# The order of waits and fills at the ends of attention, in the coded tiles and in the linear attention's first head

### What is the reference?

```python
# 1. causal softmax attention, 32 query heads, 8 key/value heads, head size 128
q, k, v = x @ w_q, x @ w_k, x @ w_v
probs = softmax(where(causal, q @ k.T * 128 ** -0.5, -inf))
x = layernorm(x + (probs @ v) @ w_o)
# 2. MLP with coded weights: each weight row is 64 codes into a codebook of 8192 rows of 8 floats
Wg, Wu, Wd = (codebook[idx].reshape(idx.shape[0], -1) for idx in (idx_gate, idx_up, idx_down))
x = layernorm(x + (silu(x @ Wg.T) * (x @ Wu.T)) @ Wd.T)          # inner width 1376
# 3. linear attention, 32 heads: q, k, v = silu(x @ qkv_w.T); scores decay with distance
attn = ((q @ k.T) * decay) @ v
x = layernorm(x + (sigmoid(x @ gate_w.T) * norm_w * rms_normed(attn)) @ out_w.T)
# 4. MLP with integer weights and one scale for each matrix
x = layernorm(x + (silu(x @ Wg.T) * (x @ Wu.T)) @ Wd.T)
```

### What was edited?

The diff puts work into another order; it adds and removes no product. Seven places change. (1) The first K weights are split into high and low parts between the two halves of x instead of after them, the first K product waits for half of x only, and the load of the later codes is issued behind the first weights. (2) In the first group, for heads 1 to 3, the third transpose comes ahead of the exponentials. (3) In the last group one O product moves behind the last PV, and the third transpose of step 6 comes ahead too. (4) The first two products of a coded tile wait for the banks that they overwrite and no longer for all of the masks. (5) From tile 2 on, VectorE adds the first four down products to `acc` before the tile's first round, and the low parts of the inner values come behind them. (6) The first one-hot of tile 1 is made before the second half of tile 0. (7) In the linear attention's first head one copy of ScalarE, one addition of VectorE and the `memset` and decay of GpSimd come earlier.

```diff
@@ -95,19 +95,22 @@
         end[7] += [("W", "q", 3)]
+    if last:
+        fills[6] = [("O", 0, 1)]
     for s in range(8):
         f = fills[s]
+        turn_first = s == 7 or (first and 1 <= s < 4) or (last and s == 6)
         plan.append(("S", s))
...
         plan += f[:1]
-        if s == 7:
+        if turn_first:
             plan.append(("T", s - 1, 2))
...
             plan.append(("PV", s - 1, 0))
-            if s < 7:
+            if not turn_first:
                 plan.append(("T", s - 1, 2))
@@ -115,6 +118,8 @@
         plan += f[2:]
+        if last and s == 7:
+            plan.append(("O", 0, 2))
         plan += end[s]
@@ -303,6 +308,7 @@
                         low(i)
+                    early["first lows"](e)
                 if turn and not split_turns:
@@ -325,6 +331,8 @@
                         highs(e, half)
+                    if not normalise and half == 0:
+                        early["first highs"](e)
 
@@ -409,8 +417,6 @@
             e.dma_start(acc[:], x.rearrange("(t p) d -> p t d", p=P)).then_inc(x_loaded, 16)
-            if "B" in phases:
-                e.dma_start(codes_at[:, 1:FT, :, :].bitcast(I32), idx[:, 1:FT, :, :]).then_inc(idx_loaded, 16)
 
@@ -522,6 +528,8 @@
                     load(k, 0)
+                if "B" in phases:
+                    e.dma_start(codes_at[:, 1:FT, :, :].bitcast(I32), idx[:, 1:FT, :, :]).then_inc(idx_loaded, 16)
 
@@ -571,6 +579,8 @@
                                 e.wait_ge(unit_out, base["unit"] + u - 2)
+                            if k == "K" and first:
+                                e.wait_ge(x0_ready, (item[1] + 1) * TILES // 2)
                             if k == "K" and item[1] == 0:
@@ -628,25 +638,26 @@
 
-                e.wait_ge(x0_ready, TILES)
                 groups(e, run)
...
 
+            def a_weights_high(e, k, g, part):
+                e.wait_ge(w_loaded[k], (g + 1) * 16)
+                if not (isinstance(g, int) and g == 0):
+                    if k == "k":
+                        e.wait_ge(unit_made, cnt.base(g - 1, "unit") + 2)
+                    if k == "v":
+                        e.wait_ge(unit_made, cnt.base(g - 1, "unit") + 5)
+                    if k == "q":
+                        e.wait_ge(unit_made, cnt.base(g, "unit") - 4)
+                    if k == "o":
+                        e.wait_ge(unit_made, cnt.base(g, "unit") + 15)
+                e.activation(w_part(w_hi[k], k, part), w_part(stage[k], k, part), ACT.Copy
+                             ).then_inc(w_hi_done[k], 1)
+
+            early["first highs"] = lambda e: a_weights_high(e, "k", 0, 0)
+
             def a_scalar(e):
-                def prep(k, g, part):
-                    e.wait_ge(w_loaded[k], (g + 1) * 16)
-                    if not (isinstance(g, int) and g == 0):
-                        if k == "k":
-                            e.wait_ge(unit_made, cnt.base(g - 1, "unit") + 2)
-                        if k == "v":
-                            e.wait_ge(unit_made, cnt.base(g - 1, "unit") + 5)
-                        if k == "q":
-                            e.wait_ge(unit_made, cnt.base(g, "unit") - 4)
-                        if k == "o":
-                            e.wait_ge(unit_made, cnt.base(g, "unit") + 15)
-                    e.activation(w_part(w_hi[k], k, part), w_part(stage[k], k, part), ACT.Copy
-                                 ).then_inc(w_hi_done[k], 1)
-
                 def run(g, first, last, tail=False):
@@ -700,20 +711,22 @@
                         elif k == "W":
-                            prep(item[1], g if item[1] == "o" else g + 1, item[2])
-
-                for k in "kqv":
+                            a_weights_high(e, item[1], g if item[1] == "o" else g + 1, item[2])
+
+                for k in "qv":
                     for part in range(W_PARTS[k]):
-                        prep(k, 0, part)
+                        a_weights_high(e, k, 0, part)
                 groups(e, run)
...
 
+            def a_weights_low(e, k, g, part):
+                e.wait_ge(w_hi_done[k], g * W_PARTS[k] + part + 1)
+                e.tensor_tensor(w_part(w_lo[k], k, part), w_part(stage[k], k, part),
+                                w_part(w_hi[k], k, part).bitcast(F32), ALU.subtract).then_inc(w_ready[k], 1)
+
+            early["first lows"] = lambda e: a_weights_low(e, "k", 0, 0)
+
             def a_vector(e):
-                def prep(k, g, part):
-                    e.wait_ge(w_hi_done[k], g * W_PARTS[k] + part + 1)
-                    e.tensor_tensor(w_part(w_lo[k], k, part), w_part(stage[k], k, part),
-                                    w_part(w_hi[k], k, part).bitcast(F32), ALU.subtract).then_inc(w_ready[k], 1)
-
                 def run(g, first, last, tail=False):
@@ -790,12 +803,12 @@
                         elif k == "W":
-                            prep(item[1], g if item[1] == "o" else g + 1, item[2])
+                            a_weights_low(e, item[1], g if item[1] == "o" else g + 1, item[2])
 
                 e.wait_ge(consts_ready, 1)
-                for k in "kqv":
+                for k in "qv":
                     for part in range(W_PARTS[k]):
-                        prep(k, 0, part)
+                        a_weights_low(e, k, 0, part)
                 groups(e, run)
@@ -1063,6 +1076,8 @@
 
+                            e.wait_ge(pick["masked"], t * ROUNDS + rounds(t) - (0 if is_int(t, FT - 1) else 3 - 2 * k))
+                        if coded and half and k:
                             e.wait_ge(pick["masked"], t * ROUNDS + rounds(t))
@@ -1195,9 +1210,11 @@
                         part(2, t, par, P)
+                        if is_int(t, 0):
+                            spread_copies(1, range(1))
                     silu(t, par, m, 1)
                     high(t, par, m, 0)
-                    if nxt and coded:
+                    if nxt and coded and not is_int(t, 0):
                         spread_copies(nxt[0], range(1))
@@ -1344,14 +1361,18 @@
                     for p in range(2):
-                        if not is_int(t, 0):
+                        if not (is_int(t, 0) or is_int(t, 1) and p == 0):
                             hot(e, t, p)
-                        if lows is not None:
-                            lows(p)
+                        if late(t, 2):
+                            for i in range(1 + 2 * p):
+                                add_tile(e, t - 2, p + i)
+                    if lows is not None:
+                        lows(0)
+                        lows(1)
                     if is_int(t, 0):
...
                     for q in range(rounds(t)):
-                        if late(t, 2) and q < TILES:
+                        if late(t, 2) and TILES // 2 <= q < TILES:
                             add_tile(e, t - 2, q)
@@ -1384,6 +1405,8 @@
                         part(2, t, par, P)
+                        if is_int(t, 0):
+                            hot(e, 1, 0)
                     mult(t, par, m, 1)
@@ -1950,9 +1973,12 @@
                         scores_high(h, 0, 1)
+                        if is_int(h, 0):
+                            copy(1, h, 1, cv_whole[:, 1, :])
                         if not is_int(h, HEADS - 1):
                             weights_high(e, 0, h + 1, 2)
-                        copy(1, h, 1, cv_whole[:, 1, :])
+                        if attend:
+                            copy(1, h, 1, cv_whole[:, 1, :])
                         scores_high(h, 0, 2)
@@ -2102,6 +2128,8 @@
                         scores_scaled(a, 1, 1)
+                    if is_int(h, 0):
+                        add(kq[:, Q1, :], Z_B, 3, "z_made", 1)
                     if units:
@@ -2116,7 +2144,7 @@
                         add_output(e, a - 1, 1, 2, O_B)
-                    if units:
+                    if attend:
                         add(kq[:, Q1, :], Z_B, h * 6 + 3, "z_made", h * 4 + 1)
@@ -2216,8 +2244,9 @@
 
-                def weights_low(g, h):
-                    for piece, (blocks, src) in enumerate(W_PIECES):
+                def weights_low(g, h, pieces=range(3)):
+                    for piece in pieces:
+                        blocks, src = W_PIECES[piece]
                         e.wait_ge(cw_hi_done[g], h * 3 + piece + 1)
@@ -2242,14 +2271,19 @@
                         weight_sums(1, h)
-                        weights_low(1, h)
+                        if is_int(h, 0):
+                            weights_low(1, 0, range(2))
+                            e.wait_ge(c["t_turned"], 10)
+                            e.memset(proj, 0.0).then_inc(c["proj_zeroed"], 1)
+                            decays(0)
+                            weights_low(1, 0, range(2, 3))
+                        else:
+                            weights_low(1, h)
                     if attend:
...
                     if units:
-                        if is_int(h, 0):
-                            e.wait_ge(c["t_turned"], 10)
```

(4 more changed lines are left out.)

### What did one profiled run look like?

One profiled execution on the slowest core, in us unless ns is written; L12 is line 12 of the kernel. 1 busy time (PEld: TensorE's weight loads), 2 busy tenths in 40 slices (PEclk: granted clock), 3 DMA queues, 4 the chain that ended last, 5 costly groups with the idle time before them and its releaser, 6 DMA issues.

```text
span 2960.4 us, 61447 instructions
## 1 busy us (share of the span) xinstructions
PE 2886.5 (98%) x22062; PEld 2498.2 (84%) x22062; DVE 2098.2 (71%) x4129; ACT 1377.3 (47%) x2546; POOL 1933.7 (65%) x2046
## 2 busy tenths in 40 slices
PE   7999999999999999999999899999999999999998
PEld 6888888888789999999998688888888888888786
DVE  4676666766687777777777677777777777776756
ACT  3454444544422222222221576776777766776322
POOL 7777777777777777777775666666666666664000
PEclk9999999999999999999999999999999999999999
DMA  3111111111233333323231111111111111111111
GB/s 99 40 43 27 24 39 45 25 24 24 57 78 101 86 86 89 83 83 83 80 84 57 40 47 43 50 43 53 46 43 50 43 51 46 45 48 31 43 53 36
DMA packets 173373, 160.05 MB, mean 54 GB/s; under 512 B 52928, under 2 KB 137024, under 8 KB 173216
## 3 DMA queue, kind: packets, MB, share of 16 engines
q1 hardware_dynamic: 117552, 91.11, 10.4%
q10 hardware_dynamic: 15696, 57.15, 5.6%
q0 software_dynamic: 39968, 9.57, 4.1%
HBM read 151.04 MB, written 6.68 MB: 53 GB/s over the span
## 4 chain that ended last, share of the span: by engine, by line
PE 92%; DVE 5%; ACT 1%; issue 1%; DMA 0%; POOL 0%; DVEq 0%; SPq 0%; ACTq 0%
PE bank L448 24%; PE bank L450 23%; PE bank L449 23%; PE bank L1036 18%; PE bank L610 2%; DVE bf_code L1279 1%; PE bank L1647 1%; DVE acc L1231 1%; DVE plain_code L1334 1%; DVE stats L262 0%; DVE x_lo L252 0%; ACT plain_a L679 0%; DVE acc L275 0%; DMA acc<-in_x_dram 0%; PE bank L1020 0%
## 5 line engine op out<-in xcount | busy, mean ns | idle before, releaser
L848 POOL DMA_INDIRECT gathered_rows<-in_codebook_dram,codes_at x1224 | 1217.8, 995 | 374.9 <-issue 372.7
L1036 PEld LDWEIGHTS bank<-bf_code 128*128 128x128 bf16 x10656 | 596.2, 98 | 15.7 <-issue 9.9
L1036 PE MATMUL bank<-bf_code 128*128 128x128 bf16 x10656 | 605.2, 219 | 2.4 <-DVE bf_code L1279 2.4
L2223 POOL TENSOR_TENSOR rounded_c<-plain_c,rounded_c 128x256 fp32r<-128x256 f32 x448 | 373.7, 863 | 221.2 <-ACT rounded_c L1818 221.2
L448 PE MATMUL bank<-rounded_c 128*128 128x512 f32 (+3 forms) x1152 | 424.1, 368 | 7.4 <-ACT plain_c L1830 5.2
L450 PE MATMUL bank<-rounded_c 128*128 128x512 f32 (+3 forms) x1152 | 416.9, 362 | 0.0
L449 PE MATMUL bank<-rounded_c 128*128 128x512 f32 (+3 forms) x1152 | 415.6, 361 | 0.0
L448 PE MATMUL bank<-rounded_a 128*128 128x512 f32 (+3 forms) x768 | 275.8, 359 | 10.7 <-DVE rounded_a L783 8.2
L1172 ACT ACTIVATE fp_code<-plain_code,row_shift 128x1024 f16<-128x1024 int32 x111 | 127.3, 1147 | 337.4 <-DVE bf_code L1279 290.6
L448 PEld LDWEIGHTS bank<-rounded_c 128*128 128x128 f32 x1152 | 217.5, 189 | 73.0 <-ACT plain_c L1830 32.0
L450 PE MATMUL bank<-rounded_a 128*128 128x512 f32 (+3 forms) x768 | 268.3, 349 | 0.0
(11 more groups left out here) (170 smaller groups left out, 5909.6 us busy)
## 6 DMA issues: line engine op xcount, KB each, us to landing
plain_code<-in_picked_rows_dram ACTq DMA_DIRECT2D x109, 512.0 KB
plain_c<-in_qkv_w_dram SPq DMA_DIRECT2D x96, 256.0 KB, 3.0
gathered_rows<-in_codebook_dram,codes_at POOLq DMA_INDIRECT x1224
plain_a<-in_w_q_dram SPq DMA_DIRECT2D x8, 1024.0 KB, 5.3
plain_a<-in_w_o_dram SPq DMA_DIRECT2D x8, 1024.0 KB, 5.5
plain_c<-in_gate_w_dram SPq DMA_DIRECT2D x32, 256.0 KB, 3.1
plain_c<-in_decay_dram SPq DMA_DIRECT2D x32, 256.0 KB, 2.6
plain_c<-in_out_w_dram SPq DMA_DIRECT2D x32, 256.0 KB, 2.5
```

Source lines behind the costliest of these rows:

```text
L848: e.indirect_dma_start(gathered_rows[0:m, t % 2, k, c * CODE:(c + 1) * CODE], None, codebook, bass.IndirectOffsetOnAxis(ap=codes_at[0:m, t ...
L1036: op = e.matmul(banks[G_BANK + q % PICK_RING][:, g * P:(g + 1) * P], row_hot[:, q // 2 % 2, b, at:at + P], part[:, b, :], start=(b == 0 an ...
L2223: op = e.tensor_tensor(cw_lo[g][:, w, :, :].rearrange("p c n -> p (c n)"), src(g)[:, i * HALF_K * P:(i + 1) * HALF_K * P], cw_hi[g][:, w, ...
```

### What were the times without the change?

| what | value |
|---|---|
| time, median of 3 runs | 2954.39 us (2953.71 to 2960.14) |
| the profiled execution | 2962.58 us, its span 2960.4 us |
| TensorE (PE) matmul busy | 2886.5 us, 98% of the span |
| VectorE (DVE) busy | 2098.2 us, 71% |
| GpSimd (POOL) busy | 1933.7 us, 65% |
| ScalarE (ACT) busy | 1377.3 us, 47% |
| mean granted TensorE clock | 0.992 |

### What was expected?

The prediction took TensorE to set the time, with GpSimd's last fetch capping gains ahead of the last tile's up rows; 8.5 + 4 = 12.5 us off 2954.4 us gave about 2942 us, range 2935 to 2949 us.

### Did it help?

About level: a run takes 0.16% less time than it did.

Over 20 runs of each, the kernel after took 2951.73 us in the median (2946.85 to 2956.06), and the kernel before 2957.10 us (2953.61 to 2963.96). The ratio is 0.9984 with a 95% interval of 0.9978 to 0.9990: 0.16% faster, about 5 us, where 12.5 us were forecast, and 2951.73 us lies above the range that ends at 2949 us. Of its distance to the forecast 2942 us, 9.7 us, 2.7 us come from the starting point: the forecast went out from the 2954.39 us of three runs of the kernel before. The profiled execution of after took 2955.62 us, its span 2953.4 us.

What follows compares the result with a forecast made beforehand.

Steps and rivals of the forecast that it cites:

- TensorE sets the time before the change: Whole kernel: TensorE is busy for 98% of the span, so the change can win only its idle time.
- 21 us of TensorE's idle time go ahead of the last tile: Ahead of the linear attention: nine tenths of 23.4 us of TensorE's waits, 21 us, are taken as removed.
- The up rows' transposition needs the last fetch: Last tile: up rows, transposed at about 1612 us, need the last fetch; 12 us of gain become a new wait.
- 8.5 us still come off at this point: Last tile's up rows: fetched rows are there at about 1604 us, so TensorE comes 8 to 9 us earlier.
- The sum of 12.5 us: Whole kernel: 8.5 us at the last tile's up rows plus 4 us in the linear attention's first head.
- nothing in the change makes fetching faster: GpSimd's codebook fetches: the last starts at 1600.5 us, its rows there at about 1604 us, about 3 us allowed.
- 4 us in the linear attention's first head: Linear attention's first head: 4 of 5.3 us of waits, on a ScalarE copy (3.1) and scaled scores (2.2), go.
- The strongest way to a slower end: First head's summed weights held by GpSimd's memset and decay, exponentials by earlier transposes: about 2958 us; slower by over 0.2%: 0.03.

### Why the prediction missed

The main cause of the outcome: GpSimd's fetching of codebook rows, which nothing in the change shortens, ended only 9.5 us before TensorE asked for the last rows, and with the new order it ended 4 to 10 us later. Whatever TensorE gains ahead of that point it loses there, in a wait of 26.3 us. Everything but the linear attention's part, run alone, gave a ratio of 1.0004 (0.9995 to 1.0013) to the kernel before, and the linear attention's part alone gave 0.9974 (0.9964 to 0.9984), no less of a gain than the whole change with 0.9984 (0.9978 to 0.9990). With 36 of the 1224 fetches left out, the whole change took 2919.1 us and the kernel before 2959.9 us: without that limit it is worth 40.8 us.

Point by point:

- **TensorE sets the time before the change, and the reordered work stands before its waits: right.** With 36 fetches fewer the kernel before took 0.9998 of its time, so the fetches did not hold it. The waits ahead of the linear attention fell, those on attention's low parts from 8.2 to 2.8 us, on the additions from 7.6 to 1.0 us and on the masks from 5.2 to 0.9 us, and the 2.4 us on the first K weights went.
- **21 us of TensorE's idle time go ahead of the last tile: right in kind, too small.** TensorE came 28 us earlier to the last tile's gate rows, after a new wait of 7.0 us on an earlier tile's fetched weights. With 36 fetches fewer, where no such wait is left, it came 36.9 us earlier (1564.8 us, and 1601.7 us in the kernel before with the same 36 left out). A share of what was not counted is the clock. These are the windows of the kernel before and, under it, of the kernel after from 50 to 100 us (busy time with instruction counts of PE, PEld, DVE, ACT and POOL, then the granted clock):

```profile
50.00:100.00 50.00, 43.79 (x215) 38.30 (x216) 30.85 (x93) 23.72 (x62) 38.11 (x40) 0.86 0.17 36
```

```profile
50.00:100.00 50.00, 49.05 (x271) 41.01 (x271) 38.20 (x115) 27.54 (x73) 38.22 (x39) 1.00 0.16 36
```

  In the same 50 us TensorE is idle for 6.2 us in one and 0.95 us in the other, but it executes 215 products and transposes in one and 271, not quite the same ones, in the other. At the end of attention, from 785 to 815 us, the granted clock was 0.89 before and 1.00 after. The two stretches are worth about 10 us at the full clock (0.14 of 50 us and 0.11 of 30 us, an estimate from these rows); in two other executions with the old order the first had 0.93, which makes it about 7 us. A wait can cost its own length and a stretch at the lower clock behind it; the sum over the view of waits has only the first.
- **The up rows' transposition needs the last fetch, and most of the gain turns into a wait there: right.** It is the wait of 26.3 us on the last fetched rows in the trace of after.
- **8.5 us still come off at this point: wrong, and this is the step that failed.** The sum of 12.5 us has 8.5 us from it, and the runs show none. It rested on the sentence that nothing in the change makes fetching faster, from which it took the fetches to end where they did. They ended later. In the two profiled executions with the old order and all fetches the last one starts at 1598.1 and 1600.5 us, in the four with the new order in attention at 1604.9 to 1608.4 us; the mean time from fetch to fetch, over 1223 of them, went from 1.304 and 1.306 us to 1.313 us in the whole change and 1.310 us in it without the linear attention's part. With 36 fetches left out of both kernels the last one starts at 1552.5 us in the old order and at 1561.1 us in the new one. By the means, 1599.3 and 1606.5 us, the delay is 7.2 us. The slack is 9.5 us, which is what the trace of before has between the rows' landing (1600.5 us, 0.9 us of execution, and 1.3 us to landing as in the trace of after) and 1612.2 us. The restart of TensorE's clock takes 1.7 us more. With both, next to nothing is left: the linear attention's first product starts at 1634.7 to 1637.8 us in the three executions with attention's old order, and at 1634.6 to 1638.0 us in the four with the new one and all fetches, whose mean is 0.6 us earlier.
- **4 us in the linear attention's first head: right in kind, too small.** From the linear attention's first product to the end, the two executions with its old order in the old kernel took 1320.3 and 1322.6 us and the third, with the other parts changed, 1321.3 us; the five with the new order took 1314.4 to 1316.6 us. The means differ by 5.9 us. The wait on copies lost 2.4 us, of which a new wait on another copy takes 1.1 us back, and that on scaled scores its 2.2 us. The longest wait, 3.1 us, had also been followed by products of 0.63 us: from 1675 to 1700 us the granted clock was 0.86 before and 1.00 after. TensorE's wait on GpSimd there stayed at 0.7 us, so the earlier memset and decay held nothing up.
- **The strongest way to a slower end, GpSimd's memset and decay before the summed weights and later exponentials: did not happen.** But it looked for a cost on TensorE's way, and the cost that came was on the fetches' way.

What can delay a fetch is seen in the trace of after. First GpSimd, then VectorE in the same five microseconds (start us, us, instruction):

```profile
1078.87 0.94 POOL L861 DMA_INDIRECT gathered_rows<-in_codebook_dram,codes_at  x1 [0.30 <-issue]
1080.12 1.84 POOL L861 DMA_INDIRECT gathered_rows<-in_codebook_dram,codes_at  x1 [0.30 <-issue]
1082.27 0.95 POOL L861 DMA_INDIRECT gathered_rows<-in_codebook_dram,codes_at  x1 [0.30 <-issue]
```

```profile
1078.06 1.87 DVE L1248 TENSOR_TENSOR acc<-acc,bank 128x512 f32<-128x512 f32 x3
1079.86 1.28 DVE L1327 TENSOR_TENSOR rounded_code<-plain_code,rounded_code 128x512 fp32r<-128x512 f32 x2
1081.06 0.68 DVE L1351 TENSOR_TENSOR plain_code<-bank,plain_code 128x512 f32<-128x512 f32 x1
```

The fetch at 1080.12 us takes 1.84 us and not 0.94 us. It starts while VectorE makes both low parts, one after the other, from two operands that are both in the on-chip memory, where the fetch has its row numbers (`codes_at`) too. The three additions before it read a bank, and the fetch beside them takes 0.94 us. The Trainium skill says on its page "SBUF — State Buffer", under "Who interferes with whom", that a VectorE instruction with two inputs from that memory contends with a GpSimd instruction that reads it; this trace agrees, with 1.84 us against 0.94 us. While TensorE waits and VectorE does nothing, 21 fetches take 0.91 us each (19.14 us in the stretch from 1584 to 1611 us). So the fetches' pace hangs on VectorE's work and not only on GpSimd's own. In all eight traces every fetch of over 1.5 us, 19 to 30 in each, ran beside a TENSOR_TENSOR instruction of VectorE that reads no bank, and no fetch without one beside it took over 1.32 us.

In attention this accounts for most of the delay. Of the first 560 fetches, 63 to 69 ran beside such an instruction, here always the low parts of the weights. What these took above 0.94 us each came to 14.0 to 14.8 us in the three executions with attention's old order and to 15.1 to 19.3 us in the five with the new one; all others together took 6.7 to 7.9 us above it in the old order and 6.9 to 7.8 us in the new. The spread from 15.1 to 19.3 us is one between executions with the same order of attention, so how the two happen to meet counts as well.

In the coded tiles it does not account for it. From the 785th to the 1120th fetch, 9 took over 1.5 us with the linear attention's part alone, and 9 in the whole change; what grew are those of 1.1 to 1.5 us, from 50 to 66, and few of them ran beside such an instruction. Putting all of the coded tiles back brought this stretch from 449.9 to 445.3 us, and putting the additions and low parts back alone to 448.3 us. So the order of the coded tiles slows the fetches there, but by which instruction was not found. Nor did it bring the time down: the ratio stayed at 0.9980 (0.9971 to 0.9989) with the coded tiles put back, since the fetches ahead had already lost more than these 4.6 us: the 785th started at 1028.4 us there, and at 1019.1 to 1021.3 us in the three executions with attention's old order.

### What carries over to other kernels?

Before removing waits from the engine that sets the time, look for work that runs at its own pace from the start (here GpSimd's fetches) and where its end meets that engine; the distance between the two caps what all changes ahead of that point can give together, and a gain behind it counts in full. That end can itself be moved by the change: where another engine's instructions stretch the free-running work, a new order of them can make it later. Here it took 4 to 10 us of a slack of 9.5 us in 1600 us, 0.6%, so as small a slack is better counted as nothing. A cheap test is to leave a few of the suspected instructions out: with 36 of 1224 left out the change was worth 40.8 us and not 5.

### What did the runs show of the hardware that was not expected?

- One indirect fetch of 128 rows takes 0.91 us on GpSimd with VectorE idle and 0.94 us mostly, with 0.30 us to the next; beside two VectorE instructions in a row with both operands in the on-chip memory it took 1.83 to 1.85 us in the coded tiles and 1.88 to 1.95 us in attention (trace of after).
- After a wait of 26.3 us TensorE's products took 0.63 us and not 0.39 us for about 3 us, at a granted clock of 0.50, which made the following part of the kernel 1.7 us longer. In attention's first group before the change, 6.2 us of idle time in pieces of at most 2.3 us went with a granted clock of 0.86 over 50 us; with 0.95 us of idle time it was 1.00.
